# A two-layer decoder on one core: the four attentions and the layers between them rewritten as one list of jobs that alternates between the two sequences

## The chip, the cores and the metric

One NeuronCore of a Trainium2 chip runs the whole program; there is one launch. The metric is the time of one execution in microseconds (us), median of several. Beside it stands one profiled execution, whose rows are used throughout. TensorE is called PE in the rows, its weight loads PEld, VectorE DVE, ScalarE ACT, GpSimd POOL, SyncE SP (SPq is its DMA queue).

## The reference, cut to what matters

Two sequences (b = 0, 1) of 256 tokens with 128 channels pass six residual sublayers; the context has 512 rows of 96 channels for each sequence. All inputs are float32.

```python
x = x + attn0(layernorm(x))          # 16 heads of 8, 256 keys, plus the normed x itself
x = x + cross0(layernorm(x), ctx)    # 8 heads of 64, 512 context keys
x = x + mixer(layernorm(x))          # 16 heads of 8; keys split in two classes by a similarity
x = x + delta(layernorm(x))          # 16 recurrent states of 8x8 per sequence, one step per token
x = x + cross1(layernorm(x), ctx)    # 16 heads of 64, 512 context keys
x = x + feed(layernorm(x))           # 128 -> 512, exact gelu, layernorm, 512 -> 128, ternary weights

# mixer: sim = mean over heads of cos(q, g); min-max over all tokens of BOTH sequences;
# pos = sim > 0.9; a token attends to the keys of its own class and to the first 5 tokens;
# the first 5 tokens (registers) take the mean of both classes' attentions.
# delta: state = state * (1 - beta k k^T) + beta v k^T, elementwise; out = state q
```

The one place at which a sequence needs the other is the minimum and maximum of sim in the mixer. Everywhere else the two are independent.

## The kernel before

The program is written in Bass, one instruction stream for each engine with semaphores between them. Every sublayer handles both sequences at once (tiles of 512 columns, token = b*256 + position) and the sublayers come one after the other: `norm_transpose`, projections, `run_units`, `project_out`, then the residual.

**An attention** (class `Phase`, `run_units`) runs over units u: four heads of 8 (attn0, mixer: 4 units) or two heads of 64 (cross0: 4 units, cross1: 8). A unit takes four slots, two for each sequence, so one unit and one sequence are half a unit, called a *half* here: there are 8 + 8 + 8 + 16 = 40 halves. For a half PE makes:

- projections of q and k for both sequences (`aux`, L514 small heads with a copy of the weights in which each head's 8 columns stand three times, L525 and L527 for the wide ones), which ACT rounds to float16 (L934, L946) and DVE turns into a low part (L1158 to L1162, L1173, L1179); for wide heads SP copies high and low parts between partitions by DMA (`place`, L410), so that 128 rows hold high and low parts of one head of 64,
- the scores q k^T once with queries on partitions, only for the row maximum (L539 small, L542 wide; DVE takes it, L1131, L1133), the transpose of the maxima (L586), their copy with a minus (ACT L921) and a DMA that puts them as one more row into q (`rows`, L390),
- the scores again with keys on partitions (L615 small, L621 wide: two products with 128 rows for each head), the exponential in pieces of 512 columns (ACT L965), the product with the values (L643 four column tiles of 32, L650 two of 64, float32),
- for wide heads the sum over keys (POOL L477 to L480), its product with ones (L668), logarithm and exponential for the reciprocal (ACT L978, L981) and the division with one correction (DVE L1197 to L1199); for small heads a transpose (L663) and a division (L1204, L1205).

`Phase.plan` lays out by hand which auxiliary job (projection, maximum, transpose) stands in which slot. Auxiliary results take PSUM banks 3 to 5 in turn, scores banks 0 to 2, values two more. Between mixer and cross1 stands the delta rule: 8 steps j for both sequences, each a spread of k and q by a selection matrix (L819), two products (L1384, L1385), 1 + (ACT L1049), a scan along 256 tokens for each sequence (L1370), a product with q (L1379) and POOL's running sum (L462).

## Time and profile before

| | us |
|---|---|
| median of the timed executions (2) | 467.97 (467.46 to 468.47) |
| the profiled execution, its own time | 464.37 |
| its span, first to last instruction | 462.6 |
| PE / PEld busy | 369.8 / 181.0 |
| DVE / ACT / POOL busy | 300.2 / 201.2 / 120.8 |
| mean granted TensorE clock | 0.888 |

A stage here is a stretch between two marks in the trace: the first score product of attn0 starts at 28.9, that of cross0 at 92.9, cross0's last value products end about 141.4, mixer's first score product starts at 189.8, its out projection ends about 245, cross1's scores start about 317, its last value products end about 425.3. A matmul's shown duration includes the time in which its result drains, while the next one already streams: how often they can follow each other is read from the starts, not from the durations.

### The profile page before, as it was taken

Reading aid. Unit: us, or ns where it says so; the run is one execution under the profiler, and the core shown is the slowest. Engines: PE = TensorE matmul, PEld = TensorE weight load, DVE = VectorE, ACT = ScalarE, POOL = GpSimd, SP = SyncE. Lnnn points to the kernel's source line nnn. Section 1 sums busy time; section 2 is a strip of 40 time slices with the busy share of each in tenths; the row PEclk is TensorE's granted clock in tenths of the full one; section 3 lists DMA queues with packets and bytes.
Section 4 is the critical chain, followed back from the end, with each engine's and each line's share of the span. In section 5 each row is a group of like instructions: output and inputs, shape, how many; then the busy total and the mean of one; then the engine's idle time right before and its main releaser. Section 6 shows DMA issues by size and latency. Waiting matters only on the chain.

```text
span 462.6 us, 6364 instructions
## 1 busy us (share of the span) xinstructions
PE 369.8 (80%) x2210; PEld 181.0 (39%) x2210; DVE 300.2 (65%) x688; ACT 201.2 (43%) x381; POOL 120.8 (26%) x105
## 2 busy tenths in 40 slices
PE   2788877799997679898977653288999999999545
PEld 1323324244455432333425410233454555556414
DVE  5687834657724745877644899457768886663575
ACT  1255553355452521455344711033555556555141
POOL 8100000045672000000000224101545546567022
PEclk9999998899999875899799855569999999999956
DMA  7841200003000200410200000000033312300000
GB/s 219 219 95 44 68 3 1 23 9 72 12 2 14 79 0 0 104 34 15 56 2 1 2 1 0 0 11 12 13 80 70 81 45 49 82 2 0 1 1 23
DMA packets 18127, 17.85 MB, mean 39 GB/s; under 512 B 5424, under 2 KB 12336, under 8 KB 18096
## 3 DMA queue, kind: packets, MB, share of 16 engines
q1 hardware_dynamic: 18096, 17.45, 15.6%
q8 instruction: 18, 0.29, 0.3%
q14 instruction: 13, 0.11, 0.1%
HBM read 6.11 MB, written 0.26 MB: 14 GB/s over the span
## 4 chain that ended last, share of the span: by engine, by line
PE 59%; DVE 28%; ACT 5%; issue 4%; DMA 1%; POOL 1%; SPq 0%; DVEq 0%; POOLq 0%
PE ACC L650 10%; PE PS L621 9%; DVE mx L1131 6%; PE PS L542 5%; PE PS L530 4%; PE PS L525 4%; PE PS L514 3%; DVE mx L1133 3%; PE ACC L668 3%; PE PS L527 2%; PE PS L586 2%; DVE V L1370 2%; PE PS L734 2%; PE ACC L643 2%; PE PS L615 2%
## 5 line engine op out<-in xcount | busy, mean ns | idle before, releaser
L965 ACT ACTIVATE Pr<-PS 128x512 f32<-128x512 f32 x160 | 90.8, 590 | 64.9 <-PE PS L621 35.0
L477 POOL TENSOR_TENSOR Psum<-Pr 128x512 f32<-128x512 f32 x24 | 31.1, 1296 | 132.1 <-ACT Pr L965 131.6
L1133 DVE TENSOR_REDUCE mx<-PS 128x1 f32<-128x512 f32 x96 | 59.9, 679 | 7.2 <-PE PS L542 7.2
L621 PE MATMUL PS<-Q,K 128*128 128x256 f16 x384 | 56.0, 273 | 2.6 <-DMA Q<-mrow 1.5
L650 PE MATMUL ACC<-Pr,V 128*64 128x256 f32 x384 | 55.9, 396 | 0.0
L621 PEld LDWEIGHTS PS<-Q,K 128*128 128x128 f16 x384 | 34.6, 97 | 27.0 <-issue 17.3
L1131 DVE TENSOR_REDUCE mx<-PS 128x2 f32<-128x512 f32 x64 | 39.6, 681 | 2.3 <-PE PS L539 2.0
L479 POOL TENSOR_TENSOR Psum<-Psum,Pr 128x512 f32<-128x512 f32 x24 | 30.4, 1268 | 39.3 <-ACT Pr L965 39.3
L1197 DVE TENSOR_TENSOR Zs<-ACC,Zs 128x256 f32<-128x256 f32 x24 | 10.2, 424 | 44.4 <-ACT Zs L981 44.4
L542 PE MATMUL PS<-K,Q 128*128 128x512 f16 x96 | 36.0, 398 | 2.5 <-DVE mx L1133 1.1
L539 PE MATMUL PS<-Kr,Q 128*128 128x256 f16 x128 | 25.6, 294 | 10.6 <-DVE Q L1162 4.6
L457 POOL TENSOR_TENSOR zn<-zn,lng 128x512 f32<-128x512 f32 x1 | 1.3, 1266 | 119.9 <-DVE zn L1361 119.9
L650 PEld LDWEIGHTS ACC<-Pr,V 128*64 128x64 f32 x384 | 21.9, 135 | 27.0 <-issue 12.5
L480 POOL TENSOR_TENSOR Psum<-Psum,Pr 128x512 f32<-128x512 f32 x24 | 30.4, 1269 | 1.9
L530 PE MATMUL PS<-wv_c,ctxT 96*128 96x512 f32 x48 | 28.1, 723 | 1.5 <-issue 0.9
L525 PE MATMUL PS<-ctxT,wk_c 96*128 96x512 f32 x48 | 26.2, 647 | 0.7 <-DVE Q L1162 0.4
L615 PE MATMUL PS<-Q,Kr 128*128 128x512 f16 x64 | 23.8, 395 | 3.4 <-issue 3.4
L928 ACT ACTIVATE V<-PS 128x512 f32<-128x512 f32 x24 | 14.1, 595 | 25.7 <-PE PS L530 25.6
L978 ACT ACTIVATE Zs<-ACC 128x256 f32<-128x256 f32 x24 | 9.2, 383 | 34.9 <-PE ACC L668 34.9
L921 ACT ACTIVATE mrow<-PS 2x512 f16<-2x512 f32 (+3 forms) x24 | 12.2, 507 | 23.0 <-PE PS L586 23.0
L643 PE MATMUL ACC<-Pr,V 128*32 128x256 f32 x256 | 21.2, 398 | 0.2
L539 PEld LDWEIGHTS PS<-Kr,Q 128*128 128x128 f16 x128 | 9.5, 100 | 28.6 <-DVE mx L1131 12.2
(250 smaller groups left out, 582.0 us busy)
## 6 DMA issues: line engine op xcount, KB each, us to landing
K<-Kh SPq DMA_DIRECT2D x48, 128.0 KB, 2.3
K<-Kl SPq DMA_DIRECT2D x24, 128.0 KB, 2.4
Q<-Ql SPq DMA_DIRECT2D x24, 64.0 KB, 2.0
Q<-mrow SPq DMA_DIRECT2D x44, 1.0 KB, 1.7
wq_c<-in_c_Wq_dram SPq DMA_DIRECT2D x1, 512.0 KB, 9.1
wo_c<-in_c_Wo_dram SPq DMA_DIRECT2D x1, 512.0 KB, 9.2
Pr<-in_ctx_dram SPq DMA_DIRECT2D x1, 384.0 KB, 4.1
wk_c<-in_c_Wk_dram SPq DMA_DIRECT2D x1, 384.0 KB, 6.5
```

The lines of the kernel that those rows point to most:

```text
L477: alone(nc.gpsimd.tensor_tensor(t, p[:, 0, :], p[:, 1, :], ALU.add), "sums_done")
L525: last = mm(dst, wk2[ph.name][:, u * P:(u + 1) * P], ctxT[:, i * SC:(i + 1) * SC], start=True, stop=True)
L530: last = mm(dst, ctxT[:, t * P:(t + 1) * P], wv2[ph.name][:, half * 512:(half + 1) * 512], start=True, stop=True)
L539: last = mm(dst[:, e * S:(e + 1) * S], Qr[:, u % 3, j, t * P:(t + 1) * P], Kr[:, u, b * S:(b + 1) * S], start=True, stop=True)
L542: last = mm(dst, Q1[:, u % 3, i % 2, t * P:(t + 1) * P], K1[:, u % 3, i % 2, b * SC:(b + 1) * SC], start=True, stop=True)
L615: last = mm(dst, Kr[:, u, b * S + k * P:b * S + (k + 1) * P], Qr[:, u % 3, 2 * half:2 * half + 2, b * S:(b + 1) * S], start=True, stop=True)
L621: last = mm(dst[:, h * S:(h + 1) * S], K_[:, u % 3, h, keys], Q_[:, u % 3, h, b * S:(b + 1) * S], start=(first == 0), stop=(first == 1))
L643: last = mm(ACC[32 * j:32 * j + 32, a % 2, 0:S], V8[:, 2 * b + k, 4 * u + j, :], Pr[:, n % 3, j * S:(j + 1) * S], start=(k == 0), stop=(k ...
L650: last = mm(ACC[64 * h:64 * h + 64, a % 2, 0:S], V[:, b * 4 + kt, (2 * u + h) * 64:(2 * u + h + 1) * 64], Pr[:, n % 3, (2 * kk + h) * S:(2 ...
L965: A(Pr[:, n % 3, half * 512:(half + 1) * 512], SC3[:, m % 3, :], ACT.Exp, scale=ph.scale).then_inc(sem("exp_done"), 1)
L1131: last = v.tensor_reduce(mx[:, u % 2, t, e:e + 2], src.rearrange("p (a s) -> p a s", a=2), AX, ALU.max)
L1133: last = v.tensor_reduce(mx[:, u % 2, t, i % 2:i % 2 + 1], src, AX, ALU.max)
```

## The change

The order of the work is one list of 503 jobs (`schedule`), each `(kind, phase, b, u, i)`; every engine walks the same list and does its part of each job. What it does:

- **Both sequences in one pipeline.** All work is by sequence (256 columns). The attentions of both form one run of halves: attn0 b=0, attn0 b=1, cross0 b=0, cross0 b=1, with the layers between (`small_tail`, `norm_jobs`, `cross_tail`, `mixer_front`) laid into the other sequence's halves by `between`. The delta rule of b=0 stands in the last halves of the mixer, that of b=1 in cross1, as does `feed(0)`. Three places have no attention beside them: `classes`, `ends`, and the end.
- **One ring.** All PE results but the wide values and sums take one of three slots of two banks (1024 columns) in the order of the list; PE waits until the slot's last user has been read.
- **Row-tiled scores.** K and q stay on their own partitions: 32 rows for a small head, 64 for a wide one. Products of two heads stand side by side in different rows of the array and different banks. A wide score is three products (high-high, high-low, low-high, L587), then one product with a single row that subtracts the maximum (L591); small ones one product and the single row (L575, L579). No DMA between partitions is left, nor the 1.0-rows in K.
- **1024 columns at a time** for exponentials (L922), maxima (L1138, L1141), K and V copies (L969, L973, L1180).
- **Spread q and k.** For small heads q and k are projected once (L667, L668), split into high and low, and spread to the 32-row layout by float16 products with a selection matrix (L680, L681); ACT copies (L955).
- **No square root.** Reciprocal roots come from Ln and Exp with a correction on DVE, so its tables are not loaded; gelu's is.
- Biases come in as products with a single row; lnb of the feed-forward layer is folded into a row (`bt`), lnw into the weights.

```diff
-    def plan(self, wide):
-        U = self.U
...
+def attentions(*parts):
+    units = [(name, b, u) for name, b in parts for u in range(PHASES[name].U)]
...
+    for a in range(-3, len(units) + 1):
+        steps.append(one("S", a, 0) + one("M", a + 1, 1) + one("PV", a - 1, 0, True) + one("PV", a - 1, 1, False) + ahead(a + 2))
+        steps.append(one("S", a, 1) + one("M", a + 2, 0) + one("PV", a, 0, False)
+                     + one("dT", a - 1, 0, True) + one("div", a - 1, 0, True)
+                     + one("den", a - 1, 0, False) + one("norm", a - 1, 0, False) + one("turn", a + 1))
...
+    two = attentions((f0, 0), (f0, 1))
...
+    between(two, delta(0)[3:], 13, 17)
+    ends = zipped(registers(1)[3:] + small_tail(f0, 1) + norm_jobs(3, 1) + norm_jobs(4, 0), k1[4:])
...
+        def slot(j):
+            k = place[j] % 3
+            return PS[:, 2 * k:2 * k + 2, :]
...
+            def scores(j):
...
+                if i == 0:
+                    after(pe, "turn", name, b, u)
...
+                        for n, (kp, qp) in enumerate(((0, 0), (0, 1), (1, 0))):
+                            for e in range(2):
+                                r = slice(64 * e, 64 * e + 64)
+                                mm(dst[:, e, k * S:(k + 1) * S], keys(name, kp, u)[r, kt], q[r, qp, :],
+                                   start=(n == 0), stop=False)
+                        for e in range(2):
+                            r = slice(64 * e, 64 * e + 1)
+                            last = mm(dst[:, e, k * S:(k + 1) * S], ones_h[r, :], shift[r, :], start=False, stop=True)
```

What stands on PE for two halves of wide heads, before in cross1 (both sequences, a piece of one unit; `Q`, `K` are q and keys, `mx` the maxima, `wo_c` is the feed-forward weight that is transposed there):

```order
441 L527 MATMUL PS<-xnT,wq_c 128x512
442 L650 MATMUL ACC<-Pr,V 64x256 x4
443 L621 MATMUL PS<-Q,K 128x256 x4
444 L525 MATMUL PS<-ctxT,wk_c 128x512
445 L621 MATMUL PS<-Q,K 128x256 x4
446 L551 MATMUL PS<-cst,wo_c 128x128 x4
447 L650 MATMUL ACC<-Pr,V 64x256 x4
448 L668 MATMUL ACC<-Psum,ones 64x256 x2
449 L621 MATMUL PS<-Q,K 128x256 x4
```

and now in cross0 for one half (`Qhl`, `Khl` high and low parts, `negm` the maxima's row, `mxw` the maxima to be transposed):

```order
205 L587 MATMUL PS<-Qhl,Khl_a 128x256 x6
206 L591 MATMUL PS<-negm,ones_h 128x256 x2
207 L587 MATMUL PS<-Qhl,Khl_a 128x256 x6
208 L591 MATMUL PS<-negm,ones_h 128x256 x2
209 L560 MATMUL PS<-Khl_a,Qhl 128x512 x2
210 L618 MATMUL ACC<-Pc,V 64x256 x4
211 L587 MATMUL PS<-Qhl,Khl_a 128x256 x6
212 L591 MATMUL PS<-negm,ones_h 128x256 x2
213 L587 MATMUL PS<-Qhl,Khl_a 128x256 x6
214 L591 MATMUL PS<-negm,ones_h 128x256 x2
215 L560 MATMUL PS<-Khl_a,Qhl 128x512 x2
216 L618 MATMUL ACC<-Pc,V 64x256 x4
```

PE changes between full rows, 64 rows, one row (a tile of 32 rows) and column tiles inside every half. Then come the sums and the turn of the next half's maxima, at the end of the half, and on ACT the reciprocal's two passes stand ahead of that turn's copy (`negm`), which the next half's scores wait for:

```order
95 L922 ACTIVATE Pc<-PS 128x1024
96 L939 ACTIVATE Zs<-ACC 128x256
97 L940 ACTIVATE Zs<-Zs 128x256
98 L928 ACTIVATE negm<-PS 128x256
99 L922 ACTIVATE Pc<-PS 128x1024
```

On PE at the end of the mixer (`scratch` and `csth`: the delta rule's spreads; `wq_c` and `wo_c` its sums and its outputs, whose turns wait for POOL and DVE; `Zc` the mixer's divisors) the delta rule of b=0 now stands between the last two halves and ahead of everything that follows:

```order
485 L532 MATMUL PS<-cst,scratch 128x128 x8
486 L818 MATMUL PS<-scratch,csth 128x256 x16
...
492 L818 MATMUL PS<-scratch,csth 128x256 x16
493 L604 MATMUL PS<-Ps,small_kv 32x256 x8
494 L532 MATMUL PS<-cst,wq_c 128x128 x2
495 L532 MATMUL PS<-cst,Zc 128x128 x2
496 L532 MATMUL PS<-cst,wo_c 128x128 x2
497 L833 MATMUL PS<-wd_o,d_gate 128x128 x2
498 L790 MATMUL PS<-small_kv,mid 5x8 x32
```

Before, it stood as a whole between the mixer's out projection and cross1, with nothing of another sublayer beside it but eight projections of V.

## Rows read from the trace of the kernel before

**Rows 1.** The page, busy time, share of the span and instructions of each engine

```profile
PE 369.8 (80%) x2210; PEld 181.0 (39%) x2210; DVE 300.2 (65%) x688; ACT 201.2 (43%) x381; POOL 120.8 (26%) x105
```

**Rows 2.** Busy time by stage: stretch, length, busy us (instructions) of each engine, clock, DMA

```profile
0.00:28.90 28.90, 16.07 (x57) 7.77 (x58) 18.06 (x47) 8.89 (x15) 11.47 (x20) 1.00 0.67 176
28.90:92.90 64.00, 51.66 (x298) 20.95 (x297) 40.60 (x100) 31.43 (x58) 0.00 (x0) 0.95 0.18 42
92.90:141.40 48.50, 46.79 (x328) 24.75 (x328) 27.04 (x54) 26.73 (x53) 29.34 (x24) 1.00 0.10 23
141.40:189.80 48.40, 38.49 (x132) 18.62 (x131) 28.06 (x84) 15.23 (x30) 1.22 (x1) 0.75 0.08 22
189.80:245.00 55.20, 45.50 (x423) 18.82 (x422) 37.08 (x86) 26.29 (x47) 0.00 (x0) 0.94 0.19 44
245.00:317.00 72.00, 43.93 (x150) 20.37 (x150) 53.26 (x122) 22.23 (x41) 11.85 (x9) 0.69 0.02 4
317.00:425.30 108.30, 106.93 (x704) 54.73 (x703) 74.29 (x148) 60.75 (x121) 60.24 (x48) 1.00 0.20 45
425.30:462.60 37.30, 20.47 (x130) 14.96 (x128) 21.80 (x50) 9.63 (x18) 6.65 (x5) 0.71 0.03 8
```

**Rows 3.** Timeline of a piece of cross0: start, us, engine, line, operation, tiles, form, count

```profile
115.01 1.09 PE L650 MATMUL ACC<-Pr,V 128*64 128x256 f32 x8
...
116.03 1.05 PE L621 MATMUL PS<-Q,K 128*128 128x256 f16 x8
...
117.00 1.08 PE L650 MATMUL ACC<-Pr,V 128*64 128x256 f32 x8
...
117.92 0.60 PE L668 MATMUL ACC<-Psum,ones 128*64 128x256 f32 x4
...
118.57 0.38 ACT L978 ACTIVATE Zs<-ACC 128x256 f32<-128x256 f32 x1 [0.81 <-PE ACC L668]
118.98 0.42 ACT L981 ACTIVATE Zs<-Zs 128x256 f32<-128x256 f32 x1
```

**Rows 4.** Timeline in the mixer: products with a single row (L520) between full ones

```profile
196.90 1.02 PE L514 MATMUL PS<-xnT,wr_mixer_q 128*128 128x512 f32 x2
...
197.85 0.60 PE L520 MATMUL PS<-cls_q,csth 1*128 1x512 f16 x2
...
198.39 0.70 PE L514 MATMUL PS<-xnT,wr_mixer_k 128*128 128x512 f32 x1
```

**Rows 5.** The groups by form: count, busy us, mean ns of one, idle before and its releaser

```profile
L965 ACT ACTIVATE Pr<-PS 128x512 f32<-128x512 f32 x160 | 90.8, 590 | 64.9 <-PE PS L621 35.0 <-PE PS L615 28.9
L1133 DVE TENSOR_REDUCE mx<-PS 128x1 f32<-128x512 f32 x96 | 59.9, 679 | 7.2 <-PE PS L542 7.2
L1197 DVE TENSOR_TENSOR Zs<-ACC,Zs 128x256 f32<-128x256 f32 x24 | 10.2, 424 | 44.4 <-ACT Zs L981 44.4
L952 ACT ACTIVATE ctxT<-ACC 96x1024 f32<-96x1024 f32 x1 | 1.0, 1019 | 0.3 <-PE ACC L676 0.3
```

**Rows 6.** Timeline of small value products (L643), four column tiles at a time

```profile
238.38 0.64 PE L643 MATMUL ACC<-Pr,V 128*32 128x256 f32 x8
238.95 0.11 PEld L615 LDWEIGHTS PS<-Q,Kr 128*128 128x128 f16 x2 [0.41 <-ACT Pr L965]
```

**Rows 7.** The chain that ended last: start, us, piece; one float32 product of 512 columns

```profile
102.28 0.86 PE PS L525 x2
```

**Rows 8.** Timeline of one step of the delta rule (both sequences)

```profile
281.02 1.43 DVE L1370 TENSOR_TENSOR_SCAN V<-V,zn 128x256 f32<-128x256 f32 x2
...
283.32 1.27 POOL L462 TENSOR_TENSOR zn<-zn,Pr 128x512 f32<-128x512 f32 x1 [2.00 <-DVE Pr L1379]
...
283.81 0.63 ACT L1049 ACTIVATE V<-V 128x512 f32<-128x512 f32 x1 [2.64 <-DVE V L1384]
```

**Rows 9.** Busy time in two stretches without attention, columns as in Rows 2

```profile
180.00:185.00 5.00, 5.00 (x10) 1.39 (x10) 0.76 (x2) 1.54 (x3) 0.00 (x0) 0.50 0.01 1
...
280.00:290.00 10.00, 2.88 (x6) 0.51 (x6) 9.35 (x13) 1.26 (x2) 4.55 (x4) 0.50 0.00 0
```

More of the change, by code:

```diff
@@ L84, in __init__ @@
         self.small = dh == 8
-        self.hu = 4 if self.small else 2
-        self.U = heads // self.hu
+        self.U = heads // (4 if self.small else 2)
         self.scale = dh ** -0.5
-        self.unit0, self.chunk0 = first_unit, first_slot
-        self.ahead = [(wide.name, "k", u, i) for u in range(3) for i in range(2)] if wide else []
-        self.before, self.after = [], []
-        self.order = []
-        self.slots = []
-        self.plan(wide)
-    def values(self, a, b):
-        return [(self.name, "v", 0, i) for i in range(a, b)]
@@ new lines, with job, prepare, one @@
+PHASES = {ph.name: ph for ph in (
+    Phase("attn0", 16, 8, 0), Phase("cross0", 8, 64, 1), Phase("mixer", 16, 8, 2), Phase("cross1", 16, 64, 4))}
+def job(kind, ph="", b=0, u=0, i=0):
+    return kind, ph, b, u, i
+def prepare(name, b, p):
+    return job("prep" if PHASES[name].small else "Q", name, b, p)
+def attentions(*parts):
+    units = [(name, b, u) for name, b in parts for u in range(PHASES[name].U)]
+    def one(kind, k, i=0, small=None):
+        if not 0 <= k < len(units) or small not in (None, PHASES[units[k][0]].small):
+            return []
+        return [job(kind, *units[k], i)]
+    def ahead(k):
+        if 0 <= k < len(units) and units[k][2] % 2 == 0:
+            name, b, u = units[k]
+            return [prepare(name, b, u // 2)]
+        return []
+    steps = []
+    for a in range(-3, len(units) + 1):
[3 more added lines that the diff above has]
+                     + one("den", a - 1, 0, False) + one("norm", a - 1, 0, False) + one("turn", a + 1))
+    return steps
@@ new lines, in between, with line, norm_jobs, small_front @@
+def between(steps, jobs, start, end):
+    for i, j in enumerate(jobs):
+        steps[6 + start + i * (end - start + 1) // len(jobs)].append(j)
+def line(steps):
+    return [j for step in steps for j in step]
+def norm_jobs(n, b):
+    return [job("ln", "", b, n), job("ln2", "", b, n), job("xt", "", b, n)]
+def small_front(name, b):
+    n = PHASES[name].layer
+    return [job("kq", name, b), job("vs", name, b)]
+def small_tail(name, b):
+    return [job("zT", name, b), job("out", name, b)]
+def cross_tail(name, b):
+    return [job("out", name, b)]
@@ L147, with zipped @@
+def zipped(jobs, fill):
+    out = list(jobs)
+    for i, j in enumerate(fill):
+        out.insert((i + 1) * len(out) // (len(fill) + 1), j)
+    return out
 INPUTS = {
@@ L430, in _ @@
+            for b in range(B):
+                after(sp, "ff2", "", b)
+                sp.dma_start(out[b].rearrange("(t p) d -> p t d", p=P), x[:, 2 * b:2 * b + 2, :])\
+                    .then_inc(sem("out_done"), 16)
+            sp.wait_ge(sem("out_done"), 32)
         @block.gpsimd
         def _(pool):
+            v = nc.gpsimd
             done = {}
@@ L864, in _ @@
[L864 to L873 removed]
+                        last = transpose(dst[:, 0, a * P:(a + 1) * P], (wpj if i else wfc)[:, a * P:(a + 1) * P], ident)
@@ new lines, in then, with arrived, inverse_root @@
+            def then(ins):
+                chain[0] += 1
+                ins.then_inc(sem("act_step"), 1)
+                act.wait_ge(sem("act_step"), chain[0])
+            def arrived(j):
+                act.wait_ge(sem("ring"), place[j] + 1)
+                return slot(j)
+            def inverse_root(k, b):
+                t = slice(2 * b, 2 * b + 2)
+                then(A(rt1[:, k, t], rt2[:, k, t], ACT.Ln))
+                return A(rstd[:, k, t], rt1[:, k, t], ACT.Exp, scale=-0.5)
```

2106 lines of the change are left out of this document (1020 added, 1086 removed).

## The prediction

> **What bounds the kernel now.** I read the busy shares first: PE 80%, DVE 65%, ACT 43% [rows 1]. No engine is full over the span, so the question is where each one is. The table by stage answers it [rows 2]: the two wide attentions are PE's (46.8 of 48.5 us, 106.9 of 108.3, at full clock), and five stretches are nobody's: the head (28.9 us, PE 16.1), the way from cross0 to the mixer's scores (48.4, PE 38.5 at a mean clock of 0.75), delta rule and way to cross1 (72.0, DVE 53.3, clock 0.69), the end (37.3), and in part the small attentions (64.0 and 55.2, PE 51.7 and 45.5, DVE 40.6 and 37.1). In the timeline the starts show what PE takes [rows 3]: eight instructions L650 (four float32 products, two column tiles at a time) and a change of tile take 116.03 - 115.01 = 1.02 us, without the change 117.92 - 117.00 = 0.92; eight L621 with a change 0.97. So a product of 256 float16 columns is some 0.109, a change of tiling 0.10.
>
> A page of the Trainium skill says the same of the change: TensorEngine Tiling (Array Packing), Key Properties, has changing the mode drain TensorE; it gives no time, the trace's 0.10 stands.
>
> **PE's work, part by part.** Wide half (24 of them; now: 16 L621, 4 L542, values, sums, turn).
> - Scores: 32 instructions in place of 16, in pairs in different rows. If a pair streams as one: 16 x 0.109 = 1.74, as before; if not, 3.49.
> - Maxima: two pairs of 512 columns in place of four single ones: 0.43, was 0.86.
> - Changes of tiling: before some 5, now 13 for each half. Full to one row and back cost 0.09 each: L514 starts at 196.90 and its two instructions, 0.86 together [rows 7], end at 197.76, L520 starts at 197.85; it holds two products of 512 columns, 0.43, and L514 starts at 198.39, 0.11 after [rows 4]. The six between 64 rows and one row no row shows: 0 to 0.10 each, I take 0.05.
> - Values 4 x 0.43 = 1.7, sums 0.43, turn 0.2: unchanged.
> Sum 4.5 + 0.7 + 0.3 = 5.5 us.
> - **The new wait.** Scores of the next half wait for the copy of its maxima, which stands on ACT behind the reciprocal. From the sums' end: 0.2 drain (L668 ends about 118.35, L978 starts 118.57), L978 0.38, L981 0.42, a 256-column copy 0.38, hops 0.1: 1.5, of which PE fills 0.3 with the turn [rows 3]. So 1.2 us of idle PE a half where no job stands behind the turn, and behind PE's wait stands all that follows, maxima included. A half: 6.7. Before the same half took 48.5 / 8 = 6.1 in cross0 and 108.3 / 16 = 6.8 in cross1, projections in it [rows 2]. **The wide attention itself gains nothing**; it now carries the other layers.
> DVE (2 maxima of 1024, the three 0.42 passes) takes some 3.7, ACT two exponentials of 1.02 and 1.2 more, so neither ends later [rows 5]. The 1024-column exponential is two of 0.59 against 1.02 (the 96x1024 row); a 1024-column maximum no row shows: 0.68 to 1.36, I take 1.2.
>
> Small half (16). PE: scores 8 pairs 0.87, maxima 0.44, values 2 x 0.55 [rows 6], turns 0.43, changes 0.4, spreads 0.43 (mixer 0.86): 3.6, 4.1. The ring rules it: exponential 0 (0.54 + 0.2 + 1.02) must be read before scores 1 may start, exponential 1 before the turn, then its copy 0.38. Walked through: scores 0 at 0, maxima 0.55, values to 1.75, scores 1 from 1.85 to 2.4, maxima to 2.6, turn of divisors at 2.7, exponential 1 from 2.6 to 3.6, turn 3.7, next scores 4.55. With a spread in the slot order 6.0 (mixer 6.9). Behind a projection K (two products of 0.86, ACT 1.02, then DVE 1.2) the values' slot comes free only at 4.2, and the half takes 7.2, with a spread 8.7.
>
> **The sum, by the same stages** (their lengths before in brackets [rows 2]).
> - Head [28.9]: 21. The weights' copies on DVE and the first two q/k pieces of 512 columns go, first scores need one sequence.
> - attn0 up to cross0's first scores [64.0]: 6.5 + 7.2 + 8.7 + 7.2 + 8.7 + three with V, out and the layer norm of b=0 (9, 8.5, 4.8): 60. The head of cross0 is in it.
> - cross0 [48.5]: 8 x 6.7 + three Q of 0.95 + kq, out: 58.
> - To the mixer's scores [48.4]: the classes need both sequences, so this chain stays: last division 2.5, out 2.3, residual and layer norm 3.9, turn 1.1, q 1.9, a projection K in the way 4, similarity 3.5, its row 1, classes 4.3: 25; spread, maxima, turn: 8. 33, most of it at half clock as now (0.50 at 180 to 185 [rows 9]).
> - Mixer until the delta rule of b=0 starts [55.2 for all]: seven halves, 4 x 4.55 + 3 x 6.9, V and registers 9: 48.
> - **Delta rule of b=0**: projections and norms 8, turn and split 4, four steps of two scans (0.7 each) and two products of 0.69 (a 512-column pass as L1133's, ACT's 0.63 beside the second), 2.85 each, 11.4 [rows 5, 8], POOL's last sums 3.3, then layer norm, gates and out 7: 34. PE's order has its turns ahead of all that follows, so of this only the last mixer half is hidden. Only b=1's is hidden behind cross1. Then `ends`: four K, each 1.0 on ACT and 1.2 on DVE, between two layer norms of 2.9, first maxima: 30. Together 64 [72.0, both sequences].
> - cross1 [108.3]: 16 x 6.7 = 107, Q 7 x 0.95, V 4 x 1.8, spreads, turns and half the feed-forward 8, out 2.2; less the last maxima: 133 with 3 for the steps of the delta rule on DVE.
> - End [37.3]: 33: halves of the passes, but the out projection of all 8 units comes in one piece behind the last division.
> 21 + 60 + 58 + 33 + 48 + 64 + 133 + 33 = 450 us of span against 462.6. Before, 1.8 lie around the span (464.4), and the median of the timed runs is 3.6 above that: 450 + 1.8 + 3.6 = **455 us** against 467.97.
>
> DMA: 96 copies between partitions and 68 rows of maxima go. In the wide attentions PE was busy beside them 46.8 of 48.5 us [rows 2], so they are hidden there and I give them nothing.
>
> **Rivals.**
> 1. *The pairs do not stream together.* For: no row of before has row tiles; the score count doubles. Against: column tiles do (eight L650 in 0.92 where eight times 0.21, the rate of L525 with 256 columns, would be 1.7 [rows 3, 7]). Price: a wide half 1.74 + 0.44 = 2.2, times 24 = 52; small ones 1.3 of which the ring hides half, 16 x 0.7 = 11. It decides as soon as more than a third of the pairs' overlap is lost (22 of these 63 lead past 477). 455 + 63 = 518: slower.
> 2. *The waits fill.* The list is deep; if projections and layers fall into the 1.2 us and the ring's gaps, PE's own work is the bound: all jobs at the rates above 287, changes 30, plus what no order hides (head 17, classes 19, delta and ends 38, end 24) = 415, 420 as a median. For: in cross1 PE was 99% busy. Against: the walk above has PE wait on ACT in most halves.
> 3. *The clock.* PE at half clock through attn0 or the mixer: it fell to 0.50 where PE was busy 2.9 of 10 us [rows 9], it stayed 0.94 in the mixer with 45.5 of 55.2. New waits of 1 to 2 us could let it fall in a stage of 50 us: PE's 30 us of it double. 455 + 25 = 480: slower.
>
> A rule of the Trainium skill lies between forecast and rival 1. TensorE: Matmul & The Clock Gate, Part 3, has products in different row groups run together, weight loads too, and gives 3.07 for four of 512 columns. As an estimate from that page, a pair would be 1.54 times one, each score pair 0.142 in place of 0.109: 24 x 16 x 0.033 = 13 us more, 468. No row here shows it.
>
> **How the numbers follow.** Forecast (438 to 470): 0.42. Rival 1: 0.18. Rival 2: 0.25. Rival 3: 0.15. What is known of the terms: the changes of tiling 0 to 0.10 move 7 either way, the chains without attention (33 + 64 + 33) are worked from single rows and may be off by 10. The range for 8 in 10 takes rival 2 in and rival 1 out, with its nearer half: 412 to 500. More than 2% either way is about what can be told from no change (459 to 477 is within). Faster: rival 2 0.25 and 0.27 of the forecast's 0.42: 0.52. Within: 0.13 + 0.05 of rival 3: 0.18. Slower: 0.18 + 0.10 + 0.02: 0.30.
>
> **What would show it.** Pairs of L587 starting within 0.01 us of each other and then 0.109 apart: right; all 0.109 apart: rival 1. Idle PE ahead of L587 put down to `negm` L928: 1.2 us in most wide halves. A period of 6.7 to 8 us in cross1. DVE busiest with PE mostly idle for some 25 us around the delta rule of b=0. The clock 1.00 in attn0, cross0 and cross1 and near 0.5 in the three other places. The forecast is wrong if a wide half takes under 6 us or over 8.5, or if the place between mixer and cross1 takes under 45.

## The result, and the profile after

The kernel became slower: 566.3 us (median of 11 runs, 559.75 to 572.91) against 466.92 (median of 10, 462.25 to 469.15), ratio 1.211, 95% interval 1.206 to 1.217. Forecast were 455, in a range of 412 to 500. The profiled execution took 559.75, its span is 557.3 us, against 450 of the sum: 107 us are to be explained.

The page of the changed kernel: busy time of each engine (answers to [rows 1]), and the granted clock in 40 slices of 13.9 us.

```profile
PE 428.5 (77%) x2955; PEld 219.8 (39%) x2955; DVE 262.0 (47%) x515; ACT 212.0 (38%) x360; POOL 123.5 (22%) x116
...
PEclk9895567899996675555556656669999798999975
```

DVE has 38 us less to do than before, and 173 instructions less: this part of the change did what it says. PE's records are 58.7 us longer in all, a part of it because the same product takes longer at the lower clock. The clock strip tells where to look: two long stretches of 5 and 6, the first in attn0, the second from the end of cross0 to the start of cross1.

Busy time by stage of the changed kernel, columns as in [rows 2], cut as the sum of the prediction is: first scores, first wide scores, last wide values, first scores of the mixer, projections of the delta rule of b=0, first scores of cross1, last values, end.

```profile
0.00:25.30 25.30, 11.87 (x54) 8.48 (x58) 8.84 (x25) 6.23 (x13) 6.57 (x19) 0.95 0.64 172
25.30:103.90 78.60, 62.27 (x397) 27.18 (x397) 29.75 (x47) 34.93 (x48) 0.00 (x0) 0.71 0.02 8
103.90:170.00 66.10, 59.38 (x520) 30.06 (x520) 34.05 (x65) 28.67 (x51) 29.05 (x23) 0.97 0.00 1
170.00:220.70 50.70, 36.55 (x102) 16.61 (x101) 21.61 (x58) 11.56 (x25) 1.45 (x2) 0.63 0.00 0
220.70:287.70 67.00, 59.80 (x453) 25.45 (x452) 23.25 (x50) 27.45 (x41) 0.00 (x0) 0.52 0.01 3
287.70:371.20 83.50, 48.03 (x252) 29.19 (x248) 37.57 (x83) 23.39 (x50) 11.78 (x12) 0.60 0.02 5
371.20:523.70 152.50, 135.00 (x1107) 71.25 (x1107) 96.40 (x158) 73.11 (x124) 73.25 (x61) 0.95 0.01 2
523.70:557.30 33.60, 15.56 (x82) 11.55 (x82) 10.55 (x30) 6.61 (x11) 1.39 (x2) 0.66 0.02 5
```

Beside the forecast's sum, in its order: 25.3 (21), 78.6 (60), 66.1 (58), 50.7 (33), 67.0 (48), 83.5 (64), 152.5 (133), 33.6 (33). So the 107 us are 4 in the head, 38 in the two small attentions, 37 in the two stretches between attentions, 28 in the two wide ones, 1 at the end. No single stage holds the difference; nearly all were forecast too short.

In the mixer two numbers have to be seen together: PE busy 59.8 of 67.0 us, clock 0.52. In [rows 2] the mixer has PE busy 45.5 of 55.2 at 0.94. Closer, 66 us of it:

```profile
224.00:290.00 66.00, 59.45 (x438) 26.59 (x438) 22.61 (x51) 25.98 (x40) 0.00 (x0) 0.50 0.03 9
```

PE's records fill 90% of this stretch, and the clock is at its lower level (1.2 GHz) all through, where [rows 2] has 0.94 with 82%. More idle PE than before can't be the reason for that. (A record's length contains the drain, so 90% is not the share in which columns stream.)

A wide half in the timeline of cross0 (answers to [rows 3]; start, us, engine, line, operation, tiles, form, count, idle before and its releaser):

```profile
129.76 0.50 PE L587 MATMUL PS<-Qhl,Khl_a 64*128 64x256 f16 x6 [0.84 <-ACT negm L928]
130.19 0.28 PE L591 MATMUL PS<-negm,ones_h 1*128 1x256 f16 x2
130.40 0.50 PE L587 MATMUL PS<-Qhl,Khl_a 64*128 64x256 f16 x6
130.84 0.28 PE L591 MATMUL PS<-negm,ones_h 1*128 1x256 f16 x2
131.05 0.39 PE L560 MATMUL PS<-Khl_a,Qhl 64*128 64x512 f16 x2
131.37 1.08 PE L618 MATMUL ACC<-Pc,V 128*64 128x256 f32 x8
132.39 0.50 PE L587 MATMUL PS<-Qhl,Khl_a 64*128 64x256 f16 x6
...
134.92 0.60 PE L644 MATMUL ACC<-Psum,ones 128*64 128x256 f32 x4
135.45 0.44 PE L532 MATMUL PS<-cst,mxw 128*128 128x128 f32 x2
136.73 0.50 PE L587 MATMUL PS<-Qhl,Khl_a 64*128 64x256 f16 x6 [0.84 <-ACT negm L928]
```

136.73 - 129.76 = 6.97 us, against 6.7 forecast. Three pairs of L587 and the change to one row take 130.19 - 129.76 = 0.43, a pair of L591 and the change back 0.21: three times 0.109 and 0.10, then 0.109 and 0.10. So pairs stream as one, and each change between 64 rows and one row costs 0.10, the upper bound of the term for which the prediction took 0.05. The wait is there and is `negm`'s, 0.84 us in place of 1.2; it is counted from the end of the turn's record (0.44 us, drain included, where the sum had 0.2), so turn and wait together are 1.28 against 1.4.

The 1024-column passes of the changed kernel, by form (columns as in [rows 5]):

```profile
L1141 DVE TENSOR_REDUCE mxw<-PS 128x2 f32<-128x1024 f32 x48 | 58.5, 1223 | 30.8 <-PE PS L560 30.7
L922 ACT ACTIVATE Pc<-PS 128x1024 f32<-128x1024 f32 x48 | 49.1, 1022 | 60.9 <-PE PS L591 60.9
```

1.22 us a maximum and 1.02 an exponential, as estimated (1.2 and 1.02).

### The profile page after: what moved, and what is told of

Same layout as the page of the kernel before. It is cut to its first block and busy times, and to the rows that moved or that the text cites. A ratio compares the mean times of both kernels' runs of the same rounds, so it can differ in the third digit from the quotient of the medians.

```text
span 557.3 us, 7490 instructions
## 1 busy us (share of the span) xinstructions
PE 428.5 (77%) x2955; PEld 219.8 (39%) x2955; DVE 262.0 (47%) x515; ACT 212.0 (38%) x360; POOL 123.5 (22%) x116
## 5 line engine op out<-in xcount | busy, mean ns | idle before, releaser
L1141 DVE TENSOR_REDUCE mxw<-PS 128x2 f32<-128x1024 f32 x48 | 58.5, 1223 | 30.8 <-PE PS L560 30.7
L922 ACT ACTIVATE Pc<-PS 128x1024 f32<-128x1024 f32 x48 | 49.1, 1022 | 60.9 <-PE PS L591 60.9
L1138 DVE TENSOR_REDUCE mxw<-PS 128x4 f32<-128x1024 f32 x32 | 38.9, 1223 | 62.6 <-PE PS L554 36.6
L477 POOL TENSOR_TENSOR Psum<-Pc 128x512 f32<-128x512 f32 x24 | 30.8, 1282 | 147.7 <-ACT Pc L922 147.5
L618 PE MATMUL ACC<-Pc,V 128*64 128x256 f32 x384 | 52.8, 397 | 0.0
L479 POOL TENSOR_TENSOR Psum<-Psum,Pc 128x512 f32<-128x512 f32 x24 | 30.5, 1272 | 53.8 <-ACT Pc L922 53.6
L587 PE MATMUL PS<-Qhl,Khl_a 64*128 64x256 f16 x384 | 33.0, 279 | 7.2 <-ACT negm L928 7.2
L922 ACT ACTIVATE Ps<-PS 128x1024 f32<-128x1024 f32 x32 | 32.7, 1021 | 10.6 <-PE PS L579 10.3
L604 PE MATMUL PS<-Ps,small_kv 128*32 128x256 f32 x256 | 26.6, 555 | 7.8 <-DVE Khl_a L1180 7.1
L480 POOL TENSOR_TENSOR Psum<-Psum,Pc 128x512 f32<-128x512 f32 x24 | 30.6, 1274 | 1.9
L618 PEld LDWEIGHTS ACC<-Pc,V 128*64 128x64 f32 x384 | 23.7, 137 | 17.4 <-issue 9.0
L591 PE MATMUL PS<-negm,ones_h 1*128 1x256 f16 x192 | 27.6, 284 | 0.0
L575 PE MATMUL PS<-small_kv 32*128 32x256 f16 x128 | 22.9, 362 | 1.1 <-ACT negm L928 1.0
L579 PE MATMUL PS<-negm,ones_h 1*128 1x256 f16 x128 | 23.3, 368 | 0.0
L587 PEld LDWEIGHTS PS<-Qhl,Khl_a 64*128 64x128 f16 x384 | 13.8, 95 | 22.2 <-ACT negm L928 9.7
```

What stands on the lines that cost most here:

```text
L477: alone(v.tensor_tensor(t, p[:, :, 0, :], p[:, :, 1, :], ALU.add), "sums_done")
L479: alone(v.tensor_tensor(t, t, p[:, :, 0, :], ALU.add), "sums_done")
L480: alone(v.tensor_tensor(t, t, p[:, :, 1, :], ALU.add), "sums_done")
L587: mm(dst[:, e, k * S:(k + 1) * S], keys(name, kp, u)[r, kt], q[r, qp, :], start=(n == 0), stop=False)
L591: last = mm(dst[:, e, k * S:(k + 1) * S], ones_h[r, :], shift[r, :], start=False, stop=True)
L604: last = mm(dst[32 * h:32 * h + 32, 0, 0:S], V8[:, 2 * b + k, 4 * u + h, :], Ps[:, 2 * (c % 2) + h // 2, (2 * (h % 2) + k) * S:(2 * (h % 2 ...
```

## The experiments

Every figure of a stage below is of the one profiled execution, every figure in brackets behind a median the range of the four runs; the kernel before had 464 to 469 us beside each. Kernels with a half clock in the small attentions scattered by 1 to 4% from run to run, and in each the longest run had a lower mean clock than the shortest (e3: 571.5 us at 0.734, 552.8 at 0.781). The edits are shortened.

**e1, e2: unread products in the small attentions.** Ahead of each `M`, `S` and `prep` job, from the first scores on:

```diff
+                if kind in ("M", "S", "prep") and PHASES[name].small and ...:
+                    mm(ACC[:, 1, 0:512], csth[0:R, 0:P], csth[0:R, 0:512], start=True, stop=True)
```

with R = 128 in e1 and 32 in e2.

> The changed kernel with about 70 products more that nobody reads: in both small attentions, from the first scores on, PE runs one product of 512 float16 columns over all 128 rows, into the accumulator bank that lies idle there, ahead of each pair of maxima, each pair of scores and each spread of q and k. At full clock that is 70 x 0.213 = 15 us of added PE work. Theory 1 (the clock fell because of what PE runs there: products of 32 rows and of one row, and the waits between them): the clock rises to near 1.00 from 44 to 97 us and in the mixer, where it was 0.50, attn0 shortens from 79 to some 65 us, the mixer from 93 to some 70, and the kernel from 566 to 520 to 535. Theory 2 (the half clock only accompanies halves that are long through the ring's waits): PE gets 15 us more to do, the kernel stays at 566 or grows to 580.

> The same products in the same places, as many columns, but over 32 rows in place of 128: the same PE time. If it is the rows in use that count for the clock: it stays at 0.50 in both small attentions, each product takes 0.43 us, and the kernel grows by up to 30 us, to 570 to 595. If it is only that PE's waits are filled: as with 128 rows, 520 to 535.

Measured: 580.5 (567.2 to 588.8) and 578.7 (567.0 to 581.0). Attn0 and mixer, e1 first, then e2:

```profile
25.60:103.60 78.00, 67.21 (x430) 28.45 (x431) 29.85 (x47) 34.64 (x48) 0.00 (x0) 0.84 0.02 8
225.40:330.90 105.50, 95.37 (x558) 40.98 (x559) 31.68 (x69) 35.42 (x59) 2.14 (x3) 0.52 0.02 6
```

```profile
25.50:117.00 91.50, 81.59 (x429) 33.98 (x428) 29.75 (x47) 35.36 (x48) 0.00 (x0) 0.59 0.02 7
234.00:325.80 91.80, 81.24 (x559) 37.82 (x560) 32.03 (x69) 35.39 (x59) 2.14 (x3) 0.56 0.02 7
```

The time expected of e1 was missed: in the mixer the clock stayed low, and the products only added work. In attn0 the clock was 0.84 with 128 rows and 0.59 with 32 at the same count and columns. That points to rows, but attn0's clock scatters by as much on its own (see e12 and e13), so these two profiles decide nothing.

**e6: the small attentions' products over all rows.** The separation of the heads is left out, so the kernel computes something else; count, columns, order and waits stay.

```diff
-   r = slice(32 * (2 * i + e), 32 * (2 * i + e) + 32)    # maxima, scores; + 1 in the shift
+   r = slice(0, P)
-   ... ACT.Identity, scale=-1.0)
+   ... ACT.Identity, scale=-0.25 if small else -1.0)
```

> The changed kernel, with the maxima, scores and shifts of the two small attentions over all 128 rows, so that the heads of a block are mixed (the separation of the heads is what is left out; number, columns and order of the products, waits and transfers are the same). Products no longer stream in pairs, so at full clock PE gets 1.3 us more in each of 16 halves, 21 us in all, and loses the changes of tiling. Theory 1 (products over few rows are what lets the clock fall and keeps it down): the clock is near 1.00 in attn0 and in the mixer, the mixer's 93 us become 70 to 75, the kernel 530 to 545. Theory 2 (waits between the products are what counts): the clock stays at 0.50 there and the kernel grows by up to 42 us, to 580 to 610.

Measured: 543.1 (542.05 to 543.79), ratio to before 1.158 (1.153 to 1.163). Attn0, mixer (to the last scores) and cross1:

```profile
24.60:93.30 68.70, 54.76 (x399) 32.87 (x400) 29.75 (x47) 34.68 (x48) 0.00 (x0) 1.00 0.03 9
212.30:289.00 76.70, 61.82 (x528) 39.55 (x527) 32.19 (x70) 35.19 (x59) 2.14 (x3) 0.89 0.03 8
353.30:506.20 152.90, 135.42 (x1107) 71.39 (x1107) 96.45 (x158) 73.02 (x124) 73.29 (x61) 0.94 0.01 2
```

The clock holds (1.00 and 0.89, in place of 0.71 and 0.54 in the same stretches), the kernel is 23 us faster although, by the estimate of its expectation, PE has some 21 us more to do, and four runs lie within 1.7 us of each other: the scatter is gone with the half clock. Cross1 is untouched at 152.9. PE's records fill 80% of attn0 here at 1.00, and 90% of the mixer's stretch above at 0.50; e2 added PE time over 32 rows and had 0.59 and 0.56. So what differs is not the busy share of the records but how the small products lie on the array. Three things change together in e6, and no run separates them: the rows in use, the changes of tiling inside the scores, and that two products no longer run side by side, so that columns stream for longer. On the second there is a hint: e5 below takes the changes between 32 rows and one row out and keeps the pairs, and had 0.57 in attn0 and 0.67 in the mixer to its last scores (0.71 and 0.54 in the changed kernel). So these changes are not all of it, as far as one profile of a stage that scatters can tell.

**e5, e7, e8, e3: the wide half.** e5 lets the shift run over a head's whole block of rows (the other rows are zero); e7 puts the turn ahead of the sums; e8 does both; e3 moves the wait for `negm` to the first single-row product.

```diff
-   r = slice(64 * e, 64 * e + 1)                      # e5, e8; 32 rows in the small ones
+   r = slice(64 * e, 64 * e + 64)
-   + one("dT"...) + one("div"...) + one("den"...) + one("norm"...) + one("turn", a + 1))
+   + one("turn", a + 1) + one("dT"...) + one("div"...) + one("den"...) + one("norm"...))   # e7, e8
```

> The changed kernel, but the product that subtracts the maxima runs over a head's whole block of rows (32 in the small attentions, 64 in the wide ones) in place of its first row; the other rows of the turned maxima are zero, so the sum is the same. No change of tiling is left inside the scores. Theory 1 (each change between 64 rows and one row costs 0.10 us, as four starts in a wide half show, and eight stand in one): 24 halves x 0.8 = 19 us less, and in the small attentions another 5 to 10, 537 to 548; PE then uses more rows as well, so if rows count for the clock, some of the half-clock stretches go too. Theory 2 (the wait for the maxima takes up what PE saves, since a wide half is bound by the chain over DVE and ACT): within 8 us of the changed kernel.

> The changed kernel, with the turn of the next half's maxima ahead of the sums of this half in the job list, on PE and on ACT: the copy of the maxima no longer stands behind the reciprocal's two passes. Theory 1 (the idle PE ahead of the wide scores is that queue on ACT): the 0.84 us go down to 0.4 or less (a hop and the copy's 0.38, with the sums' 0.43 beside it), 24 x 0.5 = 12 us less, 550 to 556. Theory 2 (the next limit, POOL's sums or the ring, takes their place): no change within 4 us, and PE waits for POOL's `Psum` ahead of the sums.

> The changed kernel, but the scores no longer wait for the copy of the maxima as a whole: the wait stands ahead of the first single-row product, so the first three pairs of row-tiled products (0.43 us, in the small attentions one pair) run before it. Theory 1 (the wait is the term of the wide half that can be saved): of 0.84 us of idle PE in each wide half 0.4 goes, 24 x 0.4 = 10 us, the kernel comes to 556. Theory 2 (the half is bound by a ring or by DVE): no change, within 3 us of 566.

> Both edits at once: the shift over whole blocks of rows, and the turn of the maxima ahead of the sums. Each alone moved the kernel by less than its saving on PE: with the shift PE did 10 us less in cross1 and the stage shortened by 4; with the turn first the idle 0.75 us before the wide scores went (a half of 6.2 us where nothing stands between), and nothing was gained. Theory 1 (the two hide each other: what one saves, the wait of the other takes): together a wide half comes to some 5.4 us and the kernel to 530 to 540. Theory 2 (the wide attention is held by the chains that are threaded through it, the delta rule of the second sequence and the feed-forward, whose jobs stand at fixed places in the list): PE waits for POOL and DVE there instead, and the kernel stays at 550 to 560.

Measured: e5 557.7 (553.4 to 564.6), e7 565.9 (559.2 to 582.6), e3 563.4 (552.8 to 571.5), e8 547.0 (545.5 to 553.1). e5 gained 9 us, half or less of what its first theory had (18 to 29). A wide half in e8's timeline, the period 127.90 - 122.53 = 5.37 us:

```profile
122.53 0.50 PE L587 MATMUL PS<-Qhl,Khl_a 64*128 64x256 f16 x6
122.86 0.27 PE L591 MATMUL PS<-negm,ones_h 64*128 64x256 f16 x2
122.97 0.49 PE L587 MATMUL PS<-Qhl,Khl_a 64*128 64x256 f16 x6
...
127.31 0.65 PE L644 MATMUL ACC<-Psum,ones 128*64 128x256 f32 x4
127.90 0.28 PE L587 MATMUL PS<-Qhl,Khl_a 64*128 64x256 f16 x2
```

In e7 the half was 6.2 us with no idle ahead of L587, in e3 the idle fell from 0.84 to 0.41; by its median neither kernel gained beyond its scatter, while two of the four runs of each lie within 0.2 us of the changed kernel's shortest (559.75) or under it, so a gain of some us is not excluded. In e8 L591 now follows 0.33 after L587 and L587 0.11 after L591: no change of tiling inside the scores, 0.4 us less a job, 0.8 a half; and no idle stands ahead of L587. 6.97 became 5.37. Yet cross1 of e8:

```profile
358.40:510.50 152.10, 129.37 (x1107) 74.45 (x1107) 97.93 (x158) 73.84 (x124) 73.62 (x61) 0.92 0.01 2
```

152.1 us, as in the changed kernel. What PE waited for in cross1 (us in all, times, longest), first the changed kernel, then e8:

```profile
PE PS L587 <- ACT negm L928: 8.8, 10, 1.9
PE PS L840 <- DVE gam L1327: 3.0, 1, 3.0
```

```profile
PE PS L560 <- DVE Qhl L1186: 3.4, 4, 2.3
PE PS L532 <- DVE mxw L1141: 3.0, 1, 3.0
PE PS L840 <- DVE gam L1327: 3.0, 1, 3.0
PE PS L587 <- ACT negm L928: 2.9, 3, 1.3
```

The wait for `negm` stood in only 10 of the 16 halves, so what was taken from them is 16 x 0.8 of changes and up to 9 us of waits, some 20 us, and nothing came out. PE idles 22.7 us in place of 17.5; without `negm`'s that is 19.8 in place of 8.7, in waits of 1 to 3 us for Q, the maxima, jobs of the delta rule, the weights' sums and the out projection. Cross0 shows the same: 2.4 us shorter, where its eight halves had 6 us of changes in them. The clock falls behind such waits. The windows around one of the longest, 416 to 432 us of e8:

```profile
416.00:420.00 4.00, 0.60 (x3) 0.37 (x4) 3.75 (x7) 1.19 (x3) 1.52 (x2) 0.94 0.00 0
420.00:424.00 4.00, 4.00 (x27) 2.48 (x29) 1.42 (x4) 1.02 (x1) 0.32 (x1) 0.50 0.00 0
424.00:428.00 4.00, 3.60 (x24) 1.88 (x20) 0.86 (x3) 0.96 (x2) 0.94 (x1) 0.71 0.00 0
428.00:432.00 4.00, 3.90 (x38) 2.19 (x38) 2.95 (x6) 2.33 (x5) 2.83 (x2) 1.00 0.01 4
```

PE waits 3.0 us for DVE's `gam`, then runs full at 0.50 and 0.71 before it is back at 1.00. The e8 expectation of 530 to 540 was missed by 7 us, and so, by 3, was the 550 to 560 of its second theory, whose mechanism the trace shows: the halves no longer set cross1. By medians e8 gained 19 us, by the profiled runs 12.9, and these lie elsewhere: 4.6 in attn0 (clock 0.81 for 0.71), 2.4 in cross0, 5.3 in the mixer up to its last scores.

**e4: order of the paired products.**

```diff
-   for n, (kp, qp) in enumerate(...):
-       for e in range(2):
+   for e in range(2):
+       for n, (kp, qp) in enumerate(...):
```

> The changed kernel, with the float16 products of the wide scores in another order: three for the upper 64 rows and then three for the lower, in place of pairs that alternate. The single-row pairs stay. If the pairs stream together (0.109 us a pair), the other order costs up to 6 x 0.109 for each two column tiles, four times a half: up to 24 x 4 x 0.33 = 31 us, the kernel comes to 585 to 600. If the order of issue matters nothing (hardware starts them as rows come free): 566.

Measured: 571.9 (564.1 to 572.1), so at most a few us. Issued three and three, the products still start as pairs 0.010 us apart (0.003 in the changed kernel), and three pairs with the change take 146.08 - 145.64 = 0.44. By these starts row groups take their products past each other, and the listed order need not alternate (a record does not say which head it belongs to).

```profile
145.64 0.51 PE L587 MATMUL PS<-Qhl,Khl_a 64*128 64x256 f16 x6 [0.84 <-ACT negm L928]
146.08 0.28 PE L591 MATMUL PS<-negm,ones_h 1*128 1x256 f16 x2
```

**e9, e10, e14: unread products once more.** On e8 the products of e1 (e9); with them 12 to 20 ahead of each of seven long waits in the two stretches between the attentions (e10); both on e13 (e14).

```diff
+   quiet = {("xt", "", 1, 2, 0): 14, ("simT", "mixer", 1, 0, 0): 12, ("prep", "mixer", 0, 0, 0): 14,
+            ("oT", "", 0, 0, 0): 20, ("yT", "", 0, 0, 0): 14, ("xt", "", 1, 3, 0): 14, ("xt", "", 0, 4, 0): 14}
```

> As before this, with the unread products over all 128 rows in the small attentions as well (68 of 512 columns, 15 us of PE at full clock). With the shift over 32 rows and these, more of PE's rows are in use there than in the first experiment, where attn0 was at 0.84 and the mixer at 0.52. Theory 1 (rows in use set the clock): near 1.00 in attn0 and over 0.8 in the mixer, both together 15 to 25 us shorter than without the unread products. Theory 2 (they only add work): both together up to 20 us longer.

> As before this, and unread products over all rows (12 to 20 of 512 columns, 0.213 us each at full clock) ahead of seven long waits of PE between cross0 and the mixer and between the mixer and cross1: the turns behind layer norms, the similarity's row, the first spread of the mixer, the delta rule's sums. Theory 1 (those two stretches, 50 and 64 us at a clock of 0.61 to 0.63, are long because PE's projections run at half clock in them): each gets 6 to 10 us shorter, 12 to 20 in all. Theory 2 (they are chains of layer norms and scans on DVE, ACT and POOL, beside which PE's clock hardly counts): less than 5 us in all, or longer where the unread products end after the wait.

> As before this, with the unread products over all rows in the small attentions (68) and ahead of seven long waits of the chains, as in the tenth experiment. Theory 1 (what is left in the small attentions is the half clock, what is left in the chains is not): attn0 and mixer at 0.9 or more, each 60 to 70 us, the kernel 505 to 520. Theory 2 (the mixer's half clock stays, as it did in the ninth experiment, and the added products cost their time): 525 to 550.

Measured: e9 562.0 (559.1 to 564.8), 15 more than e8. Attn0 went to 1.00 and 68.0 us (e8: 74.0), the mixer stayed at 0.64 and grew to 96.9 (81.3). e10 542.2 (541.4 to 545.8): the stretches between the attentions 47.9 and 59.3 (e8: 51.2 and 62.3) at 0.79 and 0.82. 3 us each for a clock of 0.8 in place of 0.63: these two are chains, and their half clock is mostly a sign of waiting. e14 546.5 (542.5 to 549.4), mixer 111.5 at 0.61, so its expectation's second theory held. One full-row product beside each job left the mixer at 0.52 in e1, 0.64 in e9 and 0.61 in e14, where they cost double at half clock; in e10, with the same products in it as e9, it was at 0.75 and took 86.7 us, still 5 more than in e8, and no run says what lifted it. Of the 13 us between the profiled runs of e9 and e10, 10 are this. In attn0 the four kernels with these products had 0.84 to 1.00, the ten with 32-row products or none 0.55 to 0.95. Only with all rows in the small attentions (e6, and e15 and e16 below) was the mixer over 0.8.

**e11: no threads in cross1.** On e8: the delta rule of b=1 before cross1, out and feed-forward of b=0 behind it.

```diff
-    between(three, delta(1)[3:] + norm_jobs(4, 1), -2, 11)
-    between(three, cross_tail(y1, 0) + feed(0), 17, 29)
+    ends = ... + delta(1)[3:] + norm_jobs(4, 1)
+    return ... + line(three) + cross_tail(y1, 0) + feed(0) + cross_tail(y1, 1) + feed(1)
```

> The kernel of the eighth experiment (shift over whole blocks, turn first; a wide half then takes 5.37 us where nothing stands between, and cross1 still 152 us with 23 us of idle PE), but without the threads: the delta rule of the second sequence runs before cross1, the out projection and feed-forward of the first behind it. Theory 1 (cross1 is long through the chains threaded into it: each wait of 1 to 3 us for DVE or POOL, and the half clock that follows): cross1 falls to 16 x 5.4 + 7 + 8 + 6 = 105 to 112 us; the delta rule alone costs 25 to 30 between mixer and cross1, the feed-forward and out 25 to 28 at the end, so the kernel comes to 550 to 565: the threading gains next to nothing. Theory 2 (cross1 is long through the wide halves themselves): it stays over 130 us, and the kernel goes to 575 or more.

Measured: 586.7 (582.0 to 592.2). From the last mixer scores to cross1, cross1, end:

```profile
307.40:409.30 101.90, 43.37 (x226) 25.86 (x223) 50.81 (x111) 23.82 (x51) 21.30 (x19) 0.62 0.00 0
409.30:524.50 115.20, 106.90 (x979) 58.41 (x979) 60.28 (x87) 61.37 (x96) 61.22 (x50) 0.95 0.00 1
524.50:583.70 59.20, 31.58 (x162) 23.73 (x160) 18.24 (x54) 12.49 (x21) 1.48 (x2) 0.63 0.02 5
```

Cross1 falls from 152.1 to 115.2 (first theory). Of these 37 us, 22.5 are PE's records of the jobs that moved (129.4 to 106.9) and 14.4 idle PE (22.7 to 8.3). But the threads cost 39.6 and 25.3 us by themselves, more than I had allowed: threading takes 37 us in cross1 and saves 65. The expectation of "next to nothing" was wrong: by these stages it is worth 28 us. The medians are 40 us apart, but 13 of them are attn0's, where the same instructions ran at 0.57 in e11 and 0.81 in e8.

**e12, e13: where the threads' and fillers' jobs stand.** e12 on e8: Q projections ahead of the scores, sums, bias and out some steps apart. e13 on e12: no projections between the jobs of the two stretches.

```diff
+        steps.append(ahead(a + 2) + one("S", a, 0) + ...)                       # e12
+    between(three, [job("gsum")], 10, 10)
+    between(three, [job("tg"), job("tern", i=0), ...], 13, 17)
+    between(three, [job("bt")], 20, 20); between(three, cross_tail(y1, 0) + feed(0), 19, 29)
+    classes = cross_tail(x0, 1) + mixer_front(1) + [job("cls", f0)]             # e13: no k1[:4]
+    between(two, k1[:4] + v1[:4], -1, 10); between(three, k1[4:], 0, 4)
```

> The kernel of the eighth experiment with the threads kept but the jobs spread, so that a job of PE stands some steps behind the job of DVE, ACT or POOL that it waits for: the next Q projection ahead of the scores, the weights' sums three steps ahead of their product, the out projection of the first sequence two steps later, the bias product later. Theory 1 (PE's idle 23 us in cross1 are these waits, and half clock follows each): idle falls to 12 to 15 us, the clock there from 0.92 to 0.96, cross1 from 152 to 132 to 140 us, the kernel from 547 to 530 to 537. Theory 2 (the waits only move to the next job of the same chain): within 4 us of 547.

> The kernel of the twelfth experiment, without the eight key projections and the two value projections that stand between the jobs of the two chains (cross0 to the mixer, mixer to cross1); they stand inside the mixer's and cross1's halves now. Theory 1 (these projections lie in the chains' way: PE takes jobs in order, runs them at half clock at 3.5 us each there, and the next layer norm's turn stands behind them): the way to the mixer falls from 54 us to 38 to 44, the way to cross1 from 64 to 50 to 55; the mixer and cross1 take up to 8 us more each; the kernel comes to 520 to 530 from 539. Theory 2 (DVE, ACT and POOL set the chains, the projections lie beside them): the two stretches stay within 4 us, and the kernel grows to 545 to 555.

Measured: e12 539.5 (534.1 to 548.4), cross1 140.9 at 0.95 with 17.4 us of idle PE (expected 132 to 140, 12 to 15); 9 of the 11 us by which its profiled run is under e8's are attn0's, at 0.95 for 0.81. e13 539.5 (535.9 to 545.2), expected 520 to 530. Its two stretches were 43.8 and 48.7 us, 10.6 and 15.4 less than e12's, as the first theory had it, and the kernel was no faster. A part of the answer is attn0, where both run the same instructions in the same order; first e12, then e13:

```profile
26.60:92.00 65.40, 48.15 (x395) 22.51 (x396) 30.41 (x47) 32.93 (x47) 0.00 (x0) 0.95 0.03 9
```

```profile
27.10:106.20 79.10, 66.11 (x393) 28.55 (x392) 30.41 (x47) 33.68 (x47) 0.00 (x0) 0.67 0.03 8
```

One stage, 13.7 us apart; nothing in the rows differs but the clock, and no run says why. (The mixer and cross1, which took the projections, grew by 3.2 and 8.8.)

**e15, e16: e12 and e13 with all rows in the small attentions** (as in e6 the separation of the heads is left out), so that the clock scatters less.

> The kernel of the twelfth experiment (539 us) with the small attentions' products over all 128 rows, as in the sixth (the separation of the heads is left out again). It bounds what is to be had where the clock holds. Theory 1 (the half clock in the small attentions is a loss beside the others, so that they add): attn0 and mixer at 0.9 to 1.00, the mixer from 84 to 70 to 75 us, runs of one kernel within 2 us of each other again, 520 to 530. Theory 2 (spacing already got back what the clock had cost): 535 to 545.

> The same change to the kernel of the thirteenth experiment (539.5 us), whose two chains between the attentions had lost 11 and 15 us while attn0, mixer and cross1 had gained 14, 3 and 9. Theory 1 (attn0's 14 us, where nothing had been changed, were the clock's alone, and the chains' gain is real): 505 to 515, some 10 to 15 below the run before this. Theory 2 (the projections cost in the mixer and in cross1 what they saved in the chains): within 4 us of the run before this.

Measured: 529.1 (527.6 to 530.9) and 526.6 (526.1 to 529.6). The clock's gain adds to the spacing's: e15 is 10 us under e12, in the range of its first theory. From e15 to e16 the stretches became 10.7 and 17.3 us shorter (51.8 to 41.1, 66.2 to 48.9), the mixer 17.3 longer (74.0 to 91.3) and cross1 7.0. The projections take PE's time wherever they stand; what is left of 28 us is 3. The expected 505 to 515 was wrong.

## Why the prediction was wrong

- *"Pairs stream as one"*: right, 0.109 us a pair, what a single product took before. Rival 1 (518) came nearer to the result for a wrong reason, so its nearness is luck. The Trainium skill, TensorE: Matmul & The Clock Gate, Part 3, has products in separate row groups run together; the trace agrees, and shows none of the loss that I had estimated from its 3.07 for four.
- *"The six changes between 64 rows and one row, 0 to 0.10, I take 0.05"*: they cost 0.10. Eight of a half's thirteen are of this kind, not six; at 0.10 each that leaves the half's sum as it is, 1.3 us of changes in place of 1.0. e5 took 10.5 us of PE out of cross1.
- *"1.2 us of idle"*: right in place and releaser, 0.84 in size, and in cross1 ahead of 10 of 16 halves; the half 6.97 against 6.7. The wide half as such was foreseen within 4%.
- *"133 with 3 for the steps of the delta rule"* for cross1: wrong, 152.5. Its halves are at most 16 x 6.97 = 112 (107 in the sum); the rest was taken at 26 and is 41. The out projection of b=0 stood in the sum at 2.2 us and takes 6.4 (462.6 to 469.0). Delta rule, feed-forward and out of one sequence stood in it at 13 at most and are 22.5 us of PE's records (e8 against e11), and the waits other than `negm`'s, 8.7 us in the changed kernel, had no term of their own, nor had the lower clock behind them. e8 and e11 show that this, not the half, sets cross1: with halves of 5.37 it stays at 152.1, without threads it is 115.2. The forecast walked a half in isolation and added the rest as PE time; it had to ask of each threaded job whom PE waits for.
- *"The clock 1.00 in attn0"*, and 4.55 to 8.7 us a small half: the failed step that costs most in one place, up to 38 us over two stages. Rival 3 named the clock, at 0.15 and 25 us, for waits of 1 to 2 us between products. The waits were not the reason: over 66 us PE was 90% busy at 0.50, and e6, with the same waits, holds 1.00 and 0.89. Before, the small scores and maxima ran over 128 rows (L615, L539) and the clock was 0.95 and 0.94; the change's row tiling keeps PE as busy by its records and uses a part of the array. That this is the reason, and not the changes of tiling or the pairing, is my reading and not shown. At 0.95 (e12) attn0 takes 65.4 against 60: the ring walk was short by little.
- *Stretches between the attentions*, 33 and 64 forecast, 50.7 and 83.5 measured. Their clock was forecast near 0.5 and was 0.63 and 0.60. The sum counted a projection once ("in the way 4") where six stand in the first, one of 1.9 us and five of 3.2 to 3.8 at half clock; the last division took 7.7 us from the last values to the out projection (170.0 to 177.7), not 2.5, since the similarity row of b=0 stands ahead of the sums on PE and waits 3.9 us for DVE. In the second, delta(0) took 41.7 us from its projections to its out product (287.7 to 329.4; forecast 34), its four steps 15.2 of them (forecast 11.4), and what follows 41.8 (forecast 30). e13 gets 10.6 and 15.4 us back, but e16 shows that they then stand in the attentions.
- *Head and end*, 21 and 33: 25.3 and 33.6. *"DVE busiest around delta(0)"*: PE's records are longer there (48.0 against 37.6), at 0.60.
- *"DMA: I give them nothing"*: nothing in the runs speaks against it, none tested it.

The prediction's own signs of being wrong (a wide half under 6 or over 8.5, the place between mixer and cross1 under 45) did not occur: they watched the parts that it had right. All in all: of 107 us, 38 lie in stages that the clock held down (e6 gives 23 back by medians, with some 21 more of PE work), 37 in the two stretches, 28 in the wide attentions, of which 7 are changes of tiling (24 x 6 x 0.05). That most of these last 65 us are threads and fillers counted as cheap is shown for cross1 (e11) and for the projections in the stretches (e13), and argued for the rest. What stays open: e16, with the remedies found and without the separation of the heads, is still 61 us over the kernel before. Its cross1 takes 148 us where [rows 2] has 108.3; the delta rule and feed-forward, once for both sequences before, are chains of single passes that cost 39.6 and 25.3 us for one sequence alone (e11), against 72.0 with the way to cross1 and 37.3 for both before. I take this doubling of chains to be the larger part, but no run joins them again, so the main rival, that two separate chains cost more than any order of jobs can hide, stands untested.

## What to carry to other kernels

Row tiling saved PE no time here where the clock fell: before turning full-row products into 32-row or single-row ones, price the stage at half clock as well, and do not count on a few full-row products beside them (e1, e9, e14). Where a product over one row has zero rows beside it, run it over the whole block: same sum, no change of tiling (0.8 us a half here). When independent chains are threaded through a dense loop, the loop's own period says little; count for each threaded job the wait of the in-order engine that takes it, and expect that jobs cut by sequence keep most of their latency twice.

## What the hardware showed that I had not expected

The granted clock stayed at 0.50 for 66 us at 90% busy PE (scores in 32-row and single-row products, with values, spreads and projections between), and at 0.52 over 105 us with PE busy 95 of them in e1. The same instructions in the same order took 65.4 us at 0.95 or 79.1 at 0.67, and whole runs of one kernel lay up to 4% apart; with full rows in the small attentions the spread was 0.3 to 0.7%. A change of tiling costs 0.10 us in each direction also between 64 rows and one. Products of two row groups start 0.010 us apart even when they are issued three by three (e4).
